# A transformer block: a dequantising product moved from GpSimd to VectorE, transposes in another bank, weight work spread out

### What is the reference?

```python
h = layernorm(x) * (1 + ca) + sa
x = x + ga * (causal_attention(h, w_attn, b_attn) @ w_proj + b_proj)     # 2 x 2048 rows, C = 256, 16 heads
h = layernorm(x) * (1 + cb) + sb

def fp4_quant_dequant(x):                        # blocks of 16 along the last axis
    scale = max(max|xb| / 6, 1e-12)
    return round_to_grid(xb / scale) * scale     # grid 0, .5, 1, 1.5, 2, 3, 4, 6

def fp4_linear(x, w):                            # both operands are quantised
    return fp4_quant_dequant(x) @ fp4_quant_dequant(w).T

h = silu(fp4_linear(h, w_gate)) * fp4_linear(h, w_up)      # I = 704
x = x + gb * fp4_linear(h, w_down)
```

### What was edited?

It does five things. The second quantisation's product with its scales goes from GpSimd to VectorE, behind the second rounding operation. The six transposes of the quantised tile are made in another order, the last two into bank 0 in place of banks 2 and 3, so that they no longer wait for the gate's activation; ScalarE copies in that order too, and the transposes of the next input in bank 0 wait for that copy. In the first stage each piece's weight scaling is cut into three parts, put behind the residues of m = 0, 1 and 2. In the last group of heads the 14 moves get slots from 96 to 147, and wait for two, four and six rounded pieces in place of all six. The magnitudes of the weights lie in other places of their buffer.

```diff
-            def weight_scale(i):
+            def weight_scale(i, m):
...
-                dve.wait_ge(raw_in, 48)
-                links(dve.tensor_reduce(inv, blocks16(weights), AX.X, ALU.max, apply_absolute_value=True))
-                links(dve.tensor_scalar(scale, inv, GROW / 6.0, 1e-12 * GROW, ALU.mult, ALU.max))
-                links(dve.reciprocal(inv, scale))
-                dve.tensor_tensor(blocks16(weights), blocks16(weights), widen16(inv), ALU.mult)\
-                   .then_inc(kept["normed"], 1)
+                if m == 0:
+                    dve.wait_ge(raw_in, 48)
+                    links(dve.tensor_reduce(inv, blocks16(weights), AX.X, ALU.max, apply_absolute_value=True))
+                if m == 1:
+                    links(dve.tensor_scalar(scale, inv, GROW / 6.0, 1e-12 * GROW, ALU.mult, ALU.max))
+                    links(dve.reciprocal(inv, scale))
+                if m == 2:
+                    dve.tensor_tensor(blocks16(weights), blocks16(weights), widen16(inv), ALU.mult)\
+                       .then_inc(kept["normed"], 1)
...
-                if n >= 2:
-                    weight_scale(n - 2)
                 for what, m in ORDER:
                     if what == "first":
                         first_rest(n, m)
+                        if n >= 2:
+                            weight_scale(n - 2, m)
...
-MOVE_FROM, MOVES = 31, 2 * 2 * CT + 3 * CT
+MOVES = 2 * 2 * CT + 3 * CT
+MOVE_AT = [96, 99, 102, 105, 112, 115, 118, 121, 132, 135, 138, 141, 144, 147]
+MOVE_NEEDS = {0: 2, 2 * CT: 4, 4 * CT: 6}
+MAG_PLACE = [3, 4, 5, 0, 1, 2]
...
-        wanted += [(MOVE_FROM * SLOTS + 2 * i, ("move", i)) for i in range(MOVES)]
+        wanted += [(MOVE_AT[i], ("move", i)) for i in range(MOVES)]
...
-                            if which == 0:
-                                pe.wait_ge(quantised, 6)
+                            if which in MOVE_NEEDS:
+                                pe.wait_ge(quantised, MOVE_NEEDS[which])
...
-                        if which == 0:
+                        if which == 4 * CT:
                             dve.wait_ge(gates_ok, 2)
...
-                if (t := tile(s, par, 5)):
-                    n, b = t
-                    pool.wait_ge(q2["rounded"], n + 1)
-                    pool.tensor_tensor(blocks(act_in[:, b, 0:I]), blocks(xk2[:, b, :]), spread(sc2[:, b, :], NB2),
-                                       ALU.mult).then_inc(q2["quantised"], 1)
...
                     dve.scalar_tensor_tensor(out=xk2[:, b, :], in0=big2[:, b, :], scalar=FLOOR, in1=xk2[:, b, :],
                                              op0=ALU.max, op1=ALU.subtract).then_inc(q2["rounded"], 1)
+                    dve.wait_ge(q2["rounded"], n + 1)
+                    dve.tensor_tensor(blocks(act_in[:, b, 0:I]), blocks(xk2[:, b, :]), spread(sc2[:, b, :], NB2),
+                                      ALU.mult).then_inc(q2["quantised"], 1)
...
-                    need(dve, h2Tb_mm, n - 1)
+                    need(dve, h2Ta_mm, n - 1)
...
+                    act.wait_ge(h2Tb_mm, n + 1)
+                    need(act, down_mm, n)
+                    act.activation(h2T[:, 4:NK, :], banks[:, 0, 0:2 * P].rearrange("p (k n) -> p k n", n=P), ACT.Copy)\
+                       .then_inc(h2Tb_ok, 1)
                     act.wait_ge(h2Ta_mm, n + 1)
-                    need(act, down_mm, n)
                     act.activation(h2T[:, 0:4, :], banks[:, 6, :].rearrange("p (k n) -> p k n", n=P), ACT.Copy)\
                        .then_inc(h2Ta_ok, 1)
-                    act.wait_ge(h2Tb_mm, n + 1)
-                    act.activation(h2T[:, 4:NK, :], banks[:, 2:4, HI:HI + P], ACT.Copy).then_inc(h2Tb_ok, 1)
...
                     pe.wait_ge(q2["quantised"], n + 1)
+                    need(pe, h2Tb_ok, n)
+                    for k in range(4, NK):
+                        tr = pe.transpose(banks[:, 0, (k - 4) * P:(k - 3) * P], act_in[:, b, k * P:(k + 1) * P], identf[:])
+                    tr.then_inc(h2Tb_mm, 1)
                     need(pe, h2Ta_ok, n)
                     for k in range(4):
                         tr = pe.transpose(banks[:, 6, k * P:(k + 1) * P], act_in[:, b, k * P:(k + 1) * P], identf[:])
                     tr.then_inc(h2Ta_mm, 1)
-
-                    need(pe, silu_ok, min(s - 3, NTILE) if isinstance(s, int) else s - 3)
-                    need(pe, h2Tb_ok, n)
-                    for k in range(4, NK):
-                        tr = pe.transpose(banks[:, k - 2, HI:HI + P], act_in[:, b, k * P:(k + 1) * P], identf[:])
-                    tr.then_inc(h2Tb_mm, 1)
...
                     need(pe, hqT_ok, n)
+                    if (old := tile(s, par, 6)):
+                        pe.wait_ge(h2Tb_ok, old[0] + 1)
```

More of the change, by code:

```diff
@@ L397, in first_rest @@
                                          in1=parts[:, u, m, 0, :], op0=ALU.add, op1=ALU.subtract).then_inc(rest_ok, 1)
-            def weight_scale(i):
+            scale_links = [Chain(dve, scale_own, 3 * i) for i in range(6)]
+            def weight_scale(i, m):
                 weights, scale, inv = weight_piece(kept, i)
-                links = Chain(dve, scale_own, 3 * i)
-                dve.wait_ge(raw_in, 48)
-                links(dve.tensor_reduce(inv, blocks16(weights), AX.X, ALU.max, apply_absolute_value=True))
-                links(dve.tensor_scalar(scale, inv, GROW / 6.0, 1e-12 * GROW, ALU.mult, ALU.max))
-                links(dve.reciprocal(inv, scale))
-                dve.tensor_tensor(blocks16(weights), blocks16(weights), widen16(inv), ALU.mult)\
-                   .then_inc(kept["normed"], 1)
+                links = scale_links[i]
+                if m == 0:
[7 more added lines that the diff above has]
+                       .then_inc(kept["normed"], 1)
             def take_v(n):
@@ L1038, in weight_magnitude @@
             act.wait_ge(kept["normed"], i + 1)
-            act.activation(magnitude[0:weights.shape[0], i, 0:weights.shape[1]], weights, ACT.Abs, scale=UP * BELOW)\
+            act.activation(magnitude[0:weights.shape[0], MAG_PLACE[i], 0:weights.shape[1]], weights, ACT.Abs, scale=UP * BELOW)\
                .then_inc(magic, 1)
@@ L1043, in weight_round @@
             weights, scale, inv = weight_piece(kept, i)
-            big = magnitude[0:weights.shape[0], i, 0:weights.shape[1]]
+            big = magnitude[0:weights.shape[0], MAG_PLACE[i], 0:weights.shape[1]]
             dve.wait_ge(magic, i + 1)
```

### What does the profiler show before the change?

How to read it: one execution, slowest core, us unless ns; L and a number is a source line. 1 busy time by engine, 2 the same in 40 slices (tenths; PEclk the granted TensorE clock), 3 DMA queues, 4 the chain that set the end, 5 groups by cost and what they waited for, 6 DMA issues and landing times. The chain is left out here.

```text
span 1299.6 us, 42671 instructions
## 1 busy us (share of the span) xinstructions
PE 1207.4 (93%) x18622; PEld 742.2 (57%) x18622; DVE 1160.7 (89%) x2187; ACT 707.3 (54%) x949; POOL 341.8 (26%) x403
## 2 busy tenths in 40 slices
PE   7888889999999999999999999999867999999997
PEld 4554346556556555555555655555435667767675
DVE  5777989999999999999999999999948999999995
ACT  2334047767677767677767776777742233232232
POOL 3445011021021021121121121111223554454442
PEclk9989889999999999999999999999988999999999
DMA  6669624025025026025025024101101111111100
GB/s 181 215 188 169 180 45 72 14 55 90 14 56 92 9 53 95 12 53 93 14 53 92 16 52 84 24 12 21 31 19 30 49 41 45 37 41 45 37 29 21
DMA packets 94360, 80.57 MB, mean 62 GB/s; under 512 B 37594, under 2 KB 82780, under 8 KB 94174
## 3 DMA queue, kind: packets, MB, share of 16 engines
q1 hardware_dynamic: 91002, 74.70, 25.5%
q10 hardware_dynamic: 3172, 3.15, 0.8%
HBM read 51.72 MB, written 26.08 MB: 60 GB/s over the span
## 5 line engine op out<-in xcount | busy, mean ns | idle before, releaser
L990 DVE TENSOR_REDUCE part_max<-banks 128x1 f32<-128x512 f32 (+3 forms) x1120 | 697.3, 669 | 45.4 <-PE banks L925 23.7
L1091 ACT ACTIVATE probs<-banks 128x1024 f32<-128x1024 f32 (+3 forms) x640 | 542.0, 895 | 245.8 <-PE banks L949 244.9
L920 PE MATMUL banks<-k_in,q_in 96*32 96x512 bf16 (+3 forms) x5120 | 442.2, 352 | 22.4 <-DVE part_max L990 19.8
L949 PE MATMUL banks<-q_in,k_in 99*32 99x512 bf16 (+3 forms) x5120 | 348.0, 349 | 2.2 <-DMA q_in<-neg_rows_dram 1.4
L902 PE MATMUL banks<-probs,v_in 128*32 128x256 f32 (+2 forms) x4608 | 338.3, 369 | 8.3 <-POOL probs L1135 7.7
L920 PEld LDWEIGHTS banks<-k_in,q_in 96*32 96x32 bf16 x5120 | 146.6, 95 | 143.9 <-DVE part_max L990 60.3
L1135 POOL TENSOR_SCALAR_AFFINE_SELECT probs<-probs 128x512 f32<-128x512 f32 x128 | 83.8, 655 | 407.1 <-ACT probs L1091 407.1
L949 PEld LDWEIGHTS banks<-q_in,k_in 99*32 99x32 bf16 x5120 | 135.4, 97 | 94.5 <-ACT probs L1091 9.3
L902 PEld LDWEIGHTS banks<-probs,v_in 128*32 128x32 f32 x4608 | 133.5, 110 | 90.7 <-POOL probs L1135 14.6
L1439 PE MATMUL banks<-spare,hqT 128*128 128x352 f32 x512 | 159.0, 464 | 4.7 <-ACT hqT L1424 4.7
L1439 PEld LDWEIGHTS banks<-spare,hqT 128*128 128x128 f32 x512 | 98.1, 192 | 55.4 <-ACT hqT L1424 5.6
(11 more groups left out here) (123 smaller groups left out, 1025.9 us busy)
## 6 DMA issues: line engine op xcount, KB each, us to landing
q_in<-q_parts SPq DMA_DIRECT2D x48, 192.0 KB, 4.6
k_in<-k_parts SPq DMA_DIRECT2D x48, 192.0 KB, 5.0
q_parts<-spare SPq DMA_DIRECT2D x16, 384.0 KB, 3.8
k_parts<-spare SPq DMA_DIRECT2D x16, 384.0 KB, 5.5
v_rows<-spare SPq DMA_DIRECT2D x8, 512.0 KB, 6.6
v_stage<-v_rows SPq DMA_DIRECT2D x8, 512.0 KB, 4.3
inv_rep<-inverse_sums SPq DMA_DIRECT2D x128, 32.0 KB, 2.1
y_cols<-o_sb SPq DMA_DIRECT2D x128, 32.0 KB, 1.7
```

The lines of the kernel that those rows point to most:

```text
L920: mm = pe.matmul(banks[c:c + STRIP, bank, at:at + keys], q_in[0:KR, first + i, q0 + c:q0 + c + STRIP], k_in[0:KR, first + i, j * GT:j * GT ...
L949: mm = pe.matmul(sT[c:c + STRIP, h, lo:GT], k_in[:, buf * QUAD + h, kt * P + c:kt * P + c + STRIP], q_in[:, buf * QUAD + h, qb * GT + lo:( ...
L990: dve.reduce_max(part_max[:, qb % 2, h0:h0 + nh, t, j:j + 1], banks[:, bank, 0:nh * keys].rearrange("p (h k) -> p h k", h=nh), AX.X).then_ ...
L1091: act.activation(probs[:, s % 2, 2 * p:2 * p + 2, lo:GT], sT[:, 2 * p:2 * p + 2, lo:GT], ACT.Exp)\
```

### What were the times without the change?

| | |
|---|---|
| Time, median of 3 (range) | 1299.08 us (1295.45 to 1300.69) |
| The profiled execution: time, span | 1301.35 us, 1299.6 us |
| TensorE matmul busy | 1207.4 us (93%) |
| VectorE busy | 1160.7 us (89%) |
| ScalarE busy | 707.3 us (54%) |
| GpSimd busy | 341.8 us (26%) |
| Mean granted TensorE clock | 0.981 of full |

### What happened to the run time?

Run time went up by 1.6%.

| | before | changed |
|---|---|---|
| Time, median of 4 (range) | 1299.77 us (1295.45 to 1300.69) | 1319.11 us (1317.90 to 1321.94) |
| Ratio, 95% interval | | 1.0162 (1.0141 to 1.0183) |
| Span of the profiled execution | 1299.6 us | 1316.2 us |
| VectorE busy | 1160.7 us | 1192.5 us |
| GpSimd busy | 341.8 us | 301.6 us |

The kernel became slower by 1.6% by that ratio (the two medians alone differ by 1.5%). The time lies in the range that was forecast, 1308 to 1326 us, 2 us above the 1317 us expected. The timeline of the changed kernel shows one late weight transpose and one tile of the feed-forward stage, as in the earlier trace rows; columns are start, us, engine, line, operation.

What follows compares the result with a forecast made beforehand. The prediction took VectorE to set the pace of the feed-forward stage, with TensorE nearly as full. It summed 1299 + 27 (product) - 5 (end of attention) - 4 (first stage) = 1317 us, between 1308 and 1326 us; chance of slower 0.91.

Steps and rivals of the forecast that it cites:

- The main cause: Feed-forward stage: VectorE has no hole for the moved product, so each tile takes 10.60 us in place of 9.68 us.
- How many tiles pay: Feed-forward stage: some 30 of 32 tiles meet a saturated VectorE, +27.6 us; the drain gives back under 1 us.
- The price of one product: VectorE, feed-forward stage: 0.89 us, as for a like product in the first stage; 0.92 us with 0.03 us of hand-over.
- TensorE's wait for the gate's activation: Feed-forward stage: transposes put into bank 0 spare TensorE this wait, but TensorE doesn't set the pace; nothing counted.
- The end of attention: Weight transposes spread from slot 96 on save about 5 us of TensorE's 4.09 us wait and the 0.50 clock behind it.
- The first stage: Cutting the weight scaling into pieces gives 4 us of TensorE's 7.8 us wait for ScalarE's copy of the normalised input.
- The way to 1304 us: Both earlier stages give some 8 + 12 us and the tail costs only 25 us: no real change; chance of same 0.06.

### Why was the prediction right in its sum, and where a step of it was not?

- **The main cause: the product was put into an engine without a gap.** The prediction said that VectorE sets the pace of the feed-forward stage and that the product would add 0.92 us to each tile, 9.68 to 10.60 us. The trace shows 10.60 us. With the product alone moved to VectorE the kernel took 1329.30 us against 1298.35 us; with it given back to GpSimd and everything else of the change kept, 1292.27 us, and 9.67 us a tile. A product of the same size on VectorE that nothing waits for, with GpSimd's kept, cost nearly as much: 1323.77 us, 10.47 us a tile. In the changed kernel the product is finished 3.3 us or more before TensorE's transposes take it up. So it is VectorE's time that counts, and not the place of the product in a tile's chain.
- **How many tiles pay.** The prediction took 30 of 32, +27.6 us, less under 1 us in the drain. The stage grew from 327.6 to 355.4 us, by 27.8 us, and by 27.3 us in the run with the product alone. That is 30 tiles of 0.92 us.
- **The price of one product.** The prediction took it from an operation of the same form and shape in the first stage, 0.89 us. The trace has 0.89 us. The Trainium skill, VectorE: DVE Perf Modes, section on the TRN2 errata, has for an fp32 tensor_tensor add of N elements, measured at 512 and 2048, (N + 151)/0.96 ns; an estimate by it for a product of 704 is 891 ns, with which the trace agrees.
- **TensorE's wait for the gate's activation.** The prediction counted nothing for the transposes in bank 0. With the product back on GpSimd the stage took 328.0 us against 327.6 us, though TensorE was busy for 39.29 of 40 us in place of 38.09 us. In the changed kernel TensorE waits about 0.75 us a tile for ScalarE's copy of bank 0 instead, and has that time, since VectorE is slower.
- **The end of attention: size right, the clock's part seen only against some traces.** The prediction expected about 5 us from the 4.09 us wait of the weight transposes and the low clock behind it. From VectorE's first rounding operation to the start of the feed-forward stage, the four traces with late transposes have 53.0 us (the kernel before), 55.6 us (the product alone moved), 54.0 us (the unused product) and 55.3 us (the scaling alone cut). The two with early ones, the changed kernel and the one with the product given back, have 49.3 and 49.3 us: about 5.2 us less. This part as a window in the kernel before, with the product alone moved, and in the changed kernel (length; busy on PE, PEld, DVE, ACT, POOL; clock, DMA share, GB/s):

```profile
915.41:968.44 53.03, 42.34 (x657) 19.32 (x649) 38.17 (x50) 33.94 (x42) 15.99 (x15) 0.94 0.04 10
...
913.10:968.65 55.55, 46.24 (x657) 21.10 (x649) 38.17 (x51) 34.22 (x42) 16.01 (x15) 0.88 0.04 9
...
908.91:958.16 49.25, 42.85 (x657) 20.01 (x649) 38.41 (x50) 34.54 (x42) 15.53 (x15) 0.93 0.05 11
```

  Against the kernel before, the low clock was not saved. It moved: 0.50 of full, 1.2 GHz, from 920 to 925 us, behind the new wait of 2.73 us. There the gain comes from shorter waits: those of TensorE that the traces list in this part sum to 9.5 us before and 5.1 us after. The other three traces with late transposes wait less than the kernel before, 7.0 to 8.1 us, but at a mean clock of 0.87 to 0.88, and the same 657 matmuls keep TensorE busy for 45.8 to 46.2 us in place of 42.9 us. Against these the clock is part of the gain, as the prediction had it.
- **The first stage: size right, the reason wrong.** The prediction took 4 us from the 7.8 us that TensorE waited for ScalarE's copy of the normalised input. That wait fell to 1.8 us, but waits ahead of the transposes rose from 1.8 to 5.9 us, so the waits gave only about 2 us. What paid is the clock: the windows from 60 to 80 and 95 to 110 us had 0.83 and 0.89 and have 1.00, and the q and k matmuls from 40 to 126 us fell from 48.1 to 43.3 us. TensorE's waits ahead of matmuls at the lower clock had been 2.8 and 3.1 us long; none there is above 1.9 us now. From the start to VectorE's first rounding operation on a weight the three traces without the cut scaling have 913.1 to 915.4 us and the three with it 908.9 to 911.0 us, means 4.7 us apart. The timing of this part alone is less clear: 1296.91 us, 0.5 to 5.2 us less than before.
- **The sum.** 27.8 - 5.2 - 4.7 = 17.9 us by the traces. The times have 1319.11 - 1299.77 = 19.3 us (18.3 to 23.8 us by the interval), and 1317 us was forecast. It is luck that the first stage's term was met so closely, as the waits from which it was taken gave only half of it. The way to 1304 us, which the prediction named as the strongest to the other side, with both earlier stages giving 20 us, failed because they gave half of that.

Not settled: how much of the first stage's gain lasts to the end. The traces say about 4 us, the timing 1.4 us with a wide interval, and the stretch of attention between differs by 2 us among traces of the same instructions (913.1 and 915.4 us to the first rounding operation). From 110 to 130 us, where attention begins, the granted clock was 1.00 in the kernel before, 0.87 in the changed kernel and 0.91 with the scaling alone cut; that part of the gain is lost there is not shown. The early weight transposes were not run alone.

### What carries over to other kernels?

Before moving an operation to a faster engine, look at the target's gaps in that stage: GpSimd's 1.39 us were hidden and VectorE's 0.89 us cost 0.92 us a tile, 27 us in all. The Trainium skill, Perfetto Trace Analysis, section on optimizing Scalar/DVE operations, says that work may be taken off a saturated VectorE, even to GpSimd, but that this might not help because the two share a port; here the product on GpSimd was worth 27 us in both comparisons. When one change holds five edits, take the loss out alone: with the product given back to GpSimd the rest is 6.1 us faster than the kernel before.

### What did the runs show of the hardware that was not expected?

GpSimd's work stretches some VectorE operations and leaves others alone; in these traces it goes by where their inputs lie, and by how much GpSimd itself handles. In the drain of the changed kernel's timeline a rounding operation of 128x256 with two inputs in SBUF starts while GpSimd's quotient runs, and a like one in the ramp starts with GpSimd idle:

```profile
965.89 0.39 DVE L1350 SCALAR_TENSOR_TENSOR xk_q<-big_q,xn_q 128x256 f32<-128x256 f32 x1
...
1288.08 1.39 POOL L1295 TENSOR_TENSOR xn_q<-act_in,inv_q 128x704 f32<-128x704 f32 x1 [7.59 <-DVE inv_q L1394]
1288.19 1.55 DVE L1350 SCALAR_TENSOR_TENSOR xk_q<-big_q,xn_q 128x256 f32<-128x256 f32 x1
```

It took 1.55 us in place of 0.39 us, and ended 0.27 us after the quotient. In the kernel before, the gate's product (one input in PSUM, 0.88 us) and the reduction (one input, 0.89 us) ran beside GpSimd's 1.39 us product:

```profile
1134.21 0.88 DVE L1380 TENSOR_TENSOR act_in<-gate,banks 128x704 f32<-128x704 f32 x1
1134.37 1.39 POOL L1304 TENSOR_TENSOR act_in<-xk_q,sc_q 128x704 f32<-128x704 f32 x1 [4.02 <-DVE xk_q L1373]
1135.13 0.89 DVE L1385 TENSOR_REDUCE am_q<-act_in 128x44 f32<-128x704 f32 x1
```

They kept the lengths that they have in the changed kernel, where GpSimd is idle beside them, so that product cost VectorE nothing where it stood. The Trainium skill, SBUF — State Buffer, section Who interferes with whom, says that a VectorE instruction with two SBUF inputs and a GpSimd one that reads SBUF exclude each other, and that one with a single SBUF input, outside its two-port modes, is not affected; the trace agrees, with 1.55 us for the first kind and 0.88 and 0.89 us for the second. But a product with two inputs in SBUF beside GpSimd's operation on one column (0.72 us) kept its 0.43 us.

What GpSimd still takes from VectorE is more than the product's place would suggest. Its addition of the bias, 128x256, starts just ahead of a normalisation operation with two inputs in SBUF, here in the changed kernel:

```profile
1142.73 0.72 POOL L1308 TENSOR_TENSOR xt<-xt,gab 128x256 f32<-128x256 f32 x1
1142.80 0.94 DVE L1360 SCALAR_TENSOR_TENSOR hn<-x,mv,mod 128x256 f32<-128x256 f32 x1
```

That operation takes 0.93 to 0.95 us in every tile in which the two meet, 30 of 32 before and 31 of 32 in the changed kernel, and 0.48 us in the others. In the steady state the rounding operation above takes 0.67 us in place of 0.39 us as well. So GpSimd stretches a tile of VectorE by about 0.7 us in both kernels (0.46 and 0.28 us); what moving these two apart would give was not run.
